# Row loads spread over down panels, half panels in mid tile, and a new order of loading and splitting at the first down panels

## What was changed

- The 36 row loads go out three at a time behind the loads of panel places 8 to 19 of the first tile, not all behind panel 4.
- The two half panels take places 6 and 7 of each tile instead of the last two; the panel of the highest features, full width, is last. The second tile's residual load goes behind place 6.
- At the end of the last unit, the weights of panels 0 and 1 are loaded earlier, and the weights and activations of panels 2 and 3 are loaded before the last activations are stored.
- In the last unit weights and activations of panels 0 and 1 are split separately, at other places in the order of ScalarE and VectorE.
- Between two tiles all eight residual additions come before the splitting of the next tile's panel 1; before, four came behind it.

```diff
@@ -81,6 +81,7 @@
 BANK_A, BANK_B, BANK_C, BANK_D, BANK_E, BANK_F, BANK_AD = range(7)
 RANK_BANK = (1, 2, 4, 0)
 NPAN = FT + 1
+HALF_AT = 6
 
 
 def at_step(st, u, e):
@@ -89,6 +90,14 @@
 
 def emptied(st, u, v):
     return u * 14 + (st * 14 * FT + v)
+
+
+def panel_of(at):
+    return at if at < HALF_AT else None if at < HALF_AT + 2 else at - 2
+
+
+def acts_before(at):
+    return at if at <= HALF_AT else at - 1
 
 
 def cut_count(st, u, i):
@@ -471,30 +480,32 @@
                 sp.wait_ge(ad_lo, u + st * FT)
                 load_down_ranks(st, u)
 
-            def load_down(n, tile):
-
-                m = tile * NPAN + n
-                if n < 2 and tile % 2 == 0:
+            def load_down(at, tile):
+
+                m, f = tile * NPAN + at, panel_of(at)
+                if at < 2 and tile % 2 == 0:
                     sp.wait_ge(op_lo, (tile // 2 + 1) * 7 * FT)
                 else:
                     sp.wait_ge(wd_lo, m - 1)
-                if n < FT - 1:
-                    sp.dma_start(wraw[:, m % 2], ins["wd"][n]).then_inc(wd_in[m % 2], 32)
+                if f is not None:
+                    sp.dma_start(wraw[:, m % 2], ins["wd"][f]).then_inc(wd_in[m % 2], 32)
                 else:
                     sp.dma_start(wraw[0:HALF, m % 2], ins["wdh"]).then_inc(wd_in[m % 2], 16)
-                    sp.dma_start(wraw[HALF:P, m % 2], lora_bd[tile // 2, tile % 2, n - FT + 1].rearrange(
+                    sp.dma_start(wraw[HALF:P, m % 2], lora_bd[tile // 2, tile % 2, at - HALF_AT].rearrange(
                         "r o w -> r (o w)")).then_inc(wd_in[m % 2], 16)
 
-            def load_acts(n, tile):
-
-                st, j = tile // 2, tile % 2
-                if n < 2 and j == 0:
+            def load_acts(at, tile):
+
+                if at == HALF_AT + 1:
+                    return
+                st, j, q = tile // 2, tile % 2, acts_before(at)
+                if at < 2 and j == 0:
                     sp.wait_ge(op_lo, (st + 1) * 7 * FT)
                 else:
-                    sp.wait_ge(ac_lo, tile * FT + n - 1)
-                block = n + 1 if n < FT - 1 else 0
+                    sp.wait_ge(ac_lo, tile * FT + q - 1)
+                block = 0 if at == HALF_AT else panel_of(at) + 1
                 sp.wait_ge(act_out, acts_out(st, block if block else FT))
-                sp.dma_start(raw[:, n % 2], acts[st, j, block]).then_inc(act_in[n % 2], 16)
+                sp.dma_start(raw[:, q % 2], acts[st, j, block]).then_inc(act_in[q % 2], 16)
 
             def load_residual(tile):
 
@@ -511,26 +522,25 @@
                     sp.wait_ge(td_part, 2 * st + j + 1)
                     sp.dma_start(acts[st, j, 0, HALF:P], tmp[HALF:P, j]).then_inc(act_out, 16)
 
-            def load_rows(st):
-
-                def rows(j, half, l):
+            def load_rows(st, l, part):
+
+                def stage(to, i, j, half):
                     b0 = st * SEQ + j * TB
-                    return xs[:, b0:b0 + TB, half * KH + l]
-
-                def stage(to, i, j, half):
-                    for l in range(KH):
-                        sp.dma_start(to[:, i, l].rearrange("p (b h) -> p b h", h=H),
-                                     rows(j, half, l)).then_inc(bop_in, 16)
-
-                stage(bhr, T2, 1, 0)
-                stage(bhr, T1, 0, 0)
-                stage(blr, B11, 0, 0)
-                stage(blr, B21, 0, 1)
-                stage(blr, B22, 1, 1)
-                stage(blr, T2, 1, 1)
-                stage(blr, T4, 0, 1)
-                stage(blr, T3, 1, 1)
-                stage(bhr, T3, 1, 0)
+                    sp.dma_start(to[:, i, l].rearrange("p (b h) -> p b h", h=H),
+                                 xs[:, b0:b0 + TB, half * KH + l]).then_inc(bop_in, 16)
+
+                if part == 0:
+                    stage(bhr, T2, 1, 0)
+                    stage(bhr, T1, 0, 0)
+                    stage(blr, B11, 0, 0)
+                if part == 1:
+                    stage(blr, B21, 0, 1)
+                    stage(blr, B22, 1, 1)
+                    stage(blr, T2, 1, 1)
+                if part == 2:
+                    stage(blr, T4, 0, 1)
+                    stage(blr, T3, 1, 1)
+                    stage(bhr, T3, 1, 0)
 
             sp.wait_ge(w_lo, before * WC + WC)
             sp.wait_ge(lora_out, GATHERED)
@@ -548,30 +558,34 @@
                 with sp.Fori(2, FT - 2) as one:
                     unit(st, one)
                     next_quarters(st, one)
-                unit(st, FT - 2)
+                store_acts(st, FT - 3)
+                next_ranks(st, FT - 2)
+                for at in range(2):
+                    load_down(at, 2 * st)
+                sp.wait_ge(ad_lo, (st + 1) * FT - 2)
+                load_down_ranks(st, FT - 2)
                 store_acts(st, FT - 2)
                 sp.wait_ge(ad_lo, (st + 1) * FT - 1)
                 load_down_ranks(st, FT - 1)
-                for n in range(2):
-                    load_down(n, 2 * st)
-                for n in range(2):
-                    load_acts(n, 2 * st)
+                for at in range(2):
+                    load_acts(at, 2 * st)
+                for at in range(2, 4):
+                    load_down(at, 2 * st)
+                    load_acts(at, 2 * st)
                 store_acts(st, FT - 1)
                 load_residual(2 * st)
-                for n in range(2, NPAN):
-                    load_down(n, 2 * st)
-                    if n < FT:
-                        load_acts(n, 2 * st)
-                    if n == 3:
-                        store_down_ranks(st)
+                store_down_ranks(st)
+                for at in range(4, NPAN):
+                    load_down(at, 2 * st)
+                    load_acts(at, 2 * st)
+                    if at == HALF_AT:
                         load_residual(2 * st + 1)
-                    if n == 4 and st == 0:
-                        load_rows(1)
-                for n in range(NPAN):
-                    load_down(n, 2 * st + 1)
-                    if n < FT:
-                        load_acts(n, 2 * st + 1)
-                    if n == 14 and st == 0:
+                    if 8 <= at < 20 and st == 0:
+                        load_rows(1, (at - 8) // 3, (at - 8) % 3)
+                for at in range(NPAN):
+                    load_down(at, 2 * st + 1)
+                    load_acts(at, 2 * st + 1)
+                    if at == 14 and st == 0:
                         sp.wait_ge(lora_out, 2 * GATHERED)
                         load_first(1)
 
@@ -812,7 +826,7 @@
                 if st == 0:
                     act.wait_ge(x_saved[1], 16)
                 else:
-                    act.wait_ge(panel_done, 2 * NPAN - 2)
+                    act.wait_ge(panel_done, 2 * NPAN - 1)
                 act.wait_ge(raw_in[2], st * FT * 16 + 16)
                 copy(oph[:, K0], raw[:, 2]).then_inc(op_hi, 3)
                 act.wait_ge(raw_in[3], st * FT * 16 + 16)
@@ -926,32 +940,44 @@
                 ranks_hi(st, u + 1)
                 act_t1(st, u)
 
-            def panel_hi(n, tile):
-
-                m = tile * NPAN + n
+            def weights_hi(at, tile):
+
+                m = tile * NPAN + at
                 act.wait_ge(wd_in[m % 2], (m // 2 + 1) * 32)
-                if n < 2 and tile % 2 == 0:
-                    act.wait_ge(unit_step, at_step(tile // 2, FT - 1, P6 if n == 0 else P5))
+                if at < 2 and tile % 2 == 0:
+                    act.wait_ge(unit_step, at_step(tile // 2, FT - 1, P6 if at == 0 else P5))
                 else:
                     act.wait_ge(panel_done, m - 1)
                 copy(wdh[:, m % 2], wraw[:, m % 2]).then_inc(wd_hi, 1)
-                if n == FT:
+
+            def acts_hi(at, tile):
+
+                if at == HALF_AT + 1:
                     return
-                act.wait_ge(act_in[n % 2], tile * FT // 2 * 16 + (n // 2 + 1) * 16)
-                if n < 2 and tile % 2 == 0:
-                    act.wait_ge(unit_step, at_step(tile // 2, FT - 1, P7 if n == 0 else P4))
-                copy(acb_h[:, n % 2], raw[:, n % 2]).then_inc(ac_hi, 1)
+                q = acts_before(at)
+                act.wait_ge(act_in[q % 2], tile * FT // 2 * 16 + (q // 2 + 1) * 16)
+                if at < 2 and tile % 2 == 0:
+                    act.wait_ge(unit_step, at_step(tile // 2, FT - 1, P7 if at == 0 else P4))
+                else:
+                    act.wait_ge(panel_done, tile * NPAN + at - 1)
+                copy(acb_h[:, q % 2], raw[:, q % 2]).then_inc(ac_hi, 1)
+
+            def panel_hi(at, tile):
+                weights_hi(at, tile)
+                acts_hi(at, tile)
 
             def last_unit(st):
 
                 u = FT - 1
                 copy_p1(st, u)
                 down_ranks_hi(st, u - 1, at_step(st, u - 1, AD))
-                panel_hi(0, 2 * st)
+                weights_hi(0, 2 * st)
                 gate_t0(st, u)
```

(72 more changed lines are left out.)

## The program it belongs to

```python
def lora_add(base, inp, A, B):
    Ab = A[layer_idx][lora_indices]
    Bb = B[layer_idx][lora_indices]
    t = jnp.einsum('bri,bni->bnr', Ab, inp)
    return base + jnp.einsum('bor,bnr->bno', Bb, t) * SCALE
gate = lora_add(jnp.einsum('bnh,fh->bnf', x, W_gate), x, A_gate, B_gate)   # F = 2752, H = 1024
up = lora_add(jnp.einsum('bnh,fh->bnf', x, W_up), x, A_up, B_up)
act = jax.nn.silu(gate) * up
down = lora_add(jnp.einsum('bnf,hf->bnh', act, W_down), act, A_down, B_down)
...
x = x + _L0_cond_ref(...)   # long convolution
x = x + _L1_cond_ref(...)   # matrix picked per sequence
x = x + _L2_cond_ref(...)   # matrix picked per sequence
x = x + _L3_cond_ref(...)   # the MLP above
```

## Where the time went without the edit

| | |
|---|---|
| time, median of 3 runs | 2274.89 us (2271.15 to 2275.08) |
| the profiled execution | 2274.16 us, its span 2272.5 us |
| TensorE matmuls (PE) | busy 2126.8 us, 94% |
| VectorE (DVE) | busy 1626.6 us, 72% |
| ScalarE (ACT) | busy 978.2 us, 43% |
| mean granted TensorE clock | 0.977 |

### Profiler output for the unedited kernel

One profiled execution on the slowest core, in us unless ns is written; L12 is line 12 of the kernel. 1 busy time (PEld: TensorE's weight loads), 2 busy tenths in 40 slices (PEclk: granted clock), 3 DMA queues, 4 the chain that ended last, 5 costly groups with the idle time before them and its releaser, 6 DMA issues.

```text
span 2272.5 us, 33796 instructions
## 1 busy us (share of the span) xinstructions
PE 2126.8 (94%) x10544; PEld 1800.9 (79%) x10544; DVE 1626.6 (72%) x2079; ACT 978.2 (43%) x1222; POOL 99.4 (4%) x167
## 2 busy tenths in 40 slices
PE   2998999999996999999998399999999999999998
PEld 2997888788885788888887288888888888878886
DVE  7777999899996878878785135648878888743433
ACT  2213778778774443434332024334333433322232
POOL 3211000000001330000000000000000000000000
PEclk9999999999998999999999699999999999999999
DMA  5999999989995664334335945443434333354543
GB/s 196 388 364 341 349 350 344 343 319 356 352 350 226 194 197 117 101 95 113 93 95 180 212 151 184 168 148 100 108 97 108 92 104 103 84 192 152 182 142 129
DMA packets 255810, 449.87 MB, mean 198 GB/s; under 512 B 147030, under 2 KB 147222, under 8 KB 234518
## 3 DMA queue, kind: packets, MB, share of 16 engines
q1 hardware_dynamic: 242198, 417.08, 55.4%
q0 software_dynamic: 11392, 32.01, 4.3%
q10 hardware_dynamic: 2176, 0.26, 0.1%
HBM read 409.13 MB, written 63.73 MB: 208 GB/s over the span
## 4 chain that ended last, share of the span: by engine, by line
PE 83%; DVE 7%; DMA 3%; SPq 2%; issue 2%; ACT 2%; DVEq 0%; POOL 0%; ACTq 0%; POOLq 0%
PE ps L1756 18%; PE ps L1757 18%; PE ps L1758 18%; PE ps L1717 6%; PE ps L1719 6%; PE ps L1718 6%; PE ps L1694 3%; SPq L522 2%; PE ps L1800 2%; PE ps L1801 2%; PE ps L1727 2%; DMA wraw<-in_wd 1%; DMA araw<-picked_a 1%; PE ps L1832 1%; PE ps L1833 1%
## 5 line engine op out<-in xcount | busy, mean ns | idle before, releaser
L1756 PE MATMUL ps<-bh,oph 128*128 128x512 f32 x1216 | 478.2, 393 | 9.6 <-ACT tmp L779 6.0
L1757 PE MATMUL ps<-bl,oph 128*128 128x512 f32 x1216 | 477.9, 393 | 0.0
L1758 PE MATMUL ps<-bh,opl 128*128 128x512 f32 x1216 | 476.2, 392 | 0.0
L1276 DVE TENSOR_TENSOR wl<-W,wh 128x2048 fp32r<-128x2048 f32 x160 | 362.8, 2287 | 29.8 <-ACT wh L727 29.3
L1337 DVE TENSOR_TENSOR wdl<-wraw,wdh 128x1024 fp32r<-128x1024 f32 x92 | 112.7, 1225 | 326.1 <-ACT wdh L779 326.0
L1340 DVE TENSOR_TENSOR tmp<-ps,tmp 128x512 f32<-128x512 f32 (+1 forms) x340 | 234.1, 689 | 136.7 <-PE ps L1801 75.0
L1756 PE MATMUL ps<-acb_h,wdh 128*128 128x512 f32 (+1 forms) x736 | 282.4, 384 | 47.2 <-DVE acb_l L1337 43.0
L727 ACT ACTIVATE wh<-W 128x2048 fp32r<-128x2048 f32 x160 | 302.1, 1911 | 37.9 <-DMA W<-in_w 32.7
L1757 PE MATMUL ps<-acb_l,wdh 128*128 128x512 f32 (+1 forms) x736 | 281.5, 382 | 0.0
L1758 PE MATMUL ps<-acb_h,wdl 128*128 128x512 f32 (+1 forms) x736 | 281.3, 382 | 0.0
L1756 PEld LDWEIGHTS ps<-bh,oph 128*128 128x128 f32 x1216 | 230.7, 190 | 55.5 <-DVE opl L1337 10.8
(11 more groups left out here) (204 smaller groups left out, 2840.9 us busy)
## 6 DMA issues: line engine op xcount, KB each, us to landing
W<-in_w SPq DMA_DIRECT2D x160, 1024.0 KB, 6.2
raw<-in_wgu SPq DMA_DIRECT2D x168, 256.0 KB, 2.7
wraw<-in_wd SPq DMA_DIRECT2D x84, 512.0 KB
toep<-kpad SPq DMA_DIRECT2D x32, 1024.0 KB, 9.2
lraw<-picked_b SPq DMA_DIRECT2D x88, 256.0 KB, 4.0
raw<-kept_acts SPq DMA_DIRECT2D x88, 256.0 KB, 3.4
kept_acts<-tmp SPq DMA_DIRECT2D x84, 256.0 KB, 2.2
picked_b<-in_lora_b POOLq DMA_DIRECT2D x32, 352.0 KB, 4.6
```

The costliest lines, as they stand in the source:

```text
L1276: V.tensor_tensor(out=wl[:, c], in0=W[:, c], in1=wh[:, c].bitcast(F32), op=ALU.subtract).then_inc(w_lo, 1)
L1756: mm(to, lhsT=wh, rhs=mh, start=start, stop=False)
L1757: mm(to, lhsT=wh, rhs=ml, start=False, stop=False)
L1758: return mm(to, lhsT=wl, rhs=mh, start=False, stop=stop)
```

## A guess before measuring

TensorE sets the time except where an operand is late. Gains of 36.3 + 1.5 + 8 + 4 + 1 less 3 make 48 us, from 2274.9 to 2227 us, 8 times in 10 between 2218 and 2242 us.

## On the chip

The edit saved 2.3% of the run time.

| | before | after |
|---|---|---|
| time, median of four executions | 2273.74 us (2271.15 to 2275.08) | 2219.77 us (2216.50 to 2223.47) |
| ratio | | 0.9766, 95% interval 0.9754 to 0.9779 |
| the profiled execution, its span | 2274.16 us, 2272.5 us | 2217.24 us, 2215.6 us |
| TensorE matmuls busy | 2126.8 us, 94% | 2118.8 us, 96% |
| mean granted TensorE clock | 0.977 | 0.990 |

The account below looks back on a forecast made before the run.

Parts of the forecast that it names:

- this wait, its cause and its size: First tile: SyncE issues all 36 row loads before the next weight panel; TensorE's wait goes, 36.3 us gained.
- 1.5 us for the slow restart: After the 36.3 us wait TensorE restarts at half clock, 12 matmuls where full clock holds 19; 1.5 us gained.
- the 3.9 us wait for panel 2: Panel 2's load now starts before the last stores; about 5 us with slow restart, 10 us in two halves, 8 counted.
- the 2.2 us wait for an addition: Rank step: a panel's splitting moves back; 3.7 us with slow restart, twice 7 us, 4 counted.
- the discount: Rank step: only 4 of 7 us counted, since the new order may expose other waits.
- The late panels: Twelve steps with three row loads leave SyncE about 1.6 us for two panel loads; a few late panels, 3 us lost.
- The half panels: In mid tile they need a whole weight panel's splitting in half the matmul time, as at the tile's end before; no change.
- additions that no longer trail at the kernel's end: Kernel's end: the last panel is full instead of half wide, so additions no longer trail the matmuls; 1 us gained.

## Afterwards

### Why the time fell by 54 us, and where the prediction was off

**The main cause** is the burst of row loads in SyncE's queue. Before, 36 loads of 256 KB, in pieces of 256 bytes, held the queue for 46 us behind panel 4 of the first tile of the down projection. The weights of panel 5 stood behind them, and TensorE waited 36.3 us for their split. With these loads spread three to a panel over twelve panels, and nothing else changed, the kernel took 2234.2 us against 2271.4 us: 37 us of the 54 us, and TensorE waited for nothing among them. With the burst left where it was but fetched in pieces of 2 KB, the queue was held for 22.7 us, the wait was 17.1 us and the kernel took 2255.9 us. The prediction had this wait, its cause and its size from the chain of waits, and that was right, and so was its 1.5 us for the slow restart behind it, which took about 1.6 us (seven matmuls 0.43 us apart and one 0.37 us, where full clock has 0.23 us).

**The order of the first loads.** The prediction gave the 3.9 us wait for panel 2 to a load that comes too late, behind the last stores, and counted 8 us for both halves with the slow restarts. With only the old load order put back, the changed kernel took 2227.6 us; between equal marks of the trace (the last unit of the first half and the last store) it was 6.3 us longer, or 7.9 us without a slow clock that only the changed kernel's trace happened to have elsewhere. The wait at panel 2 went from 1.8 to 4.0 us in the first half and from 1.7 to 3.8 us in the second, and the clock behind it fell to 0.50. The mechanism and the size were right. But the prediction let the whole wait go, and 1.8 us of it stays: in the changed kernel the splitting of panel 2 waits for TensorE (1227.46 us, released by a matmul), not for a load.

**The order of splitting.** The prediction named the 2.2 us wait for an addition that VectorE reached only after splitting panel 1, and counted 4 of the 7 us it had worked out, since the new order might expose other waits. With only the old splitting order put back, the trace was 7.6 us longer between equal marks, the time 2227.0 us. 6.5 us of that are the rank step with its restart; most of the rest is a 2.1 us wait for a half panel's weights. The new order itself exposed no wait above the 1.8 us for panel 2, so this term was counted 3.6 us too small, and the discount was wrong.

**The late panels.** The prediction took off 3 us because three row issues of 1.15 us leave SyncE little time in a panel, which it put at 5.1 us. A full panel takes 5.44 us (24 matmuls 0.227 us apart; 19 in 4.00 us was too many, as matmuls cut by the ends of the stretch are counted in), and the three issues with the panel's own loads take 5.9 us a round in the changed kernel. There the queue indeed runs without a pause, and TensorE waits four times, 2.6 us in all. But that step was incomplete: with the spread alone the same loads made no panel late. There the panel loads were issued 5.44 us apart to the end, and each spent 0.37 us in the queue at first and 1.04 us at last: the panels are loaded two places ahead, and that lead took up what the loads ran over. With the half panels at the tile's end and all else changed, the queue ran without a pause too, 5.63 us a round, and no panel was late either. So late panels came only with the half panels in mid tile, and the prediction's 3 us was near the mark for another reason than its own.

**The half panels.** Here a step failed. The prediction counted no change for moving the two half panels to mid tile, since the splitting of half panels was there before at the tile's end, and 1 us for additions that no longer trail at the kernel's end. With the half panels put back at the end, the changed kernel took 2219.2 us, the same time, but by two effects that cancel. In mid tile they gain 2.2 us in the last two tiles: there is no wait of 1.0 us for free banks between them, and the end is about 1.2 us shorter, near the predicted 1 us. And they lose 4.5 us from there back to the first down panels, nearly all of it in the first two tiles, where the rows are loaded: every split of weights among them was then released by a load, where with the half panels last it was released by TensorE. The likely reason, argued and not tried by itself: two half panels are two places in the load order but last only one panel's 5.44 us on TensorE, so just before the row loads start, the lead is 5.4 us shorter, and twelve rounds of 5.9 us against 5.44 us need about as much (12 x 0.46 = 5.5 us). Why a round takes 5.9 us there and 5.63 us with the half panels last stays open. With loads of the same size in pieces of 2 KB the loss was gone too, 5.0 us between the marks, though the medians, 2217.0 and 2219.8 us, are too close to show it.

**The order of the additions.** The prediction has no term for it, and it was not tried by itself. Between the two tiles of each half TensorE waited twice for the additions before, 2.1 us in all, and once, 1.0 us, with the half panels last and the new order. By these waits the new order is worth about 1.1 us in each half, an estimate.

**The sum.** Between equal marks of the traces, from the last unit of the first half to the last store, the changed kernel is 52.2 us shorter than before. The spread added alone gave 40.5 us there, but 3.1 us of that is slow clock that the trace before has behind two short waits and the other has not, behind the same waits; so the spread is worth 37.4 us. The loads are 7.9 us, the splitting 7.6 us, the half panels with the end -2.3 us, the additions an estimated 2.2 us: 52.8 us. The closeness to 52.2 us is partly luck: each trace is one execution, a slow stretch of 1.6 us comes and goes between executions, and the spread was added to the old kernel where the others were taken from the new one. The prediction's 48 us is 4 us short: 2.6 us too little for the spread (it took off late panels), 3.6 us too little for the splitting, nothing for the additions, 2.2 us, and 3.3 us too much for the half panels with the end; these come to 0.6 us more than the whole, as above. The misses cancelled in part, and that is why the total came close.

**The price of small pieces.** Over the whole burst the DMA engines moved 239 GB/s with 256-byte pieces (218 GB/s in its middle) and 394 GB/s with as many bytes in 2 KB pieces. The Trainium skill, "DMA: Bandwidth & Descriptors", section "Why small descriptors are slow (HBM only)", gives a 256-byte piece a fixed cost of 3 cycles on top of 8. An estimate from that page is a rate lower by about a quarter; the runs show it lower by 39%, and the measurement decides. The 2 KB loads also read other blocks, which was not tried apart.

### What to carry to other kernels

A load that nobody needs soon can still be the most expensive one, if it stands in program order ahead of one that is needed: look for one line that fills the chain of a DMA queue, and spread it over the steps. Count the lead of a double-buffered load in time and not in steps: short steps just ahead of a stretch of heavy loading spend that lead. And a wait on TensorE can cost more than its length, as the clock may be slow behind it: look at the clock behind each wait in the trace, and do not call a difference of one such slow stretch (1.6 us here) real from one trace of each kernel.

### What was unexpected of the hardware

- The slow restart does not follow every short wait. The same 2.2 us wait in the same code was followed by a clock of 0.64 and 0.51 in the kernel before and by 1.00 in the first half of the kernel with the spread alone; the stretch from the last unit to the down ranks took 28.21 us with it and 26.63 us without, 1.6 us. In the second half of that same execution it took 28.21 us again. A wait of 2.5 us in the first unit of the second half was followed by a clock of 0.50 before and by 1.00 with the spread alone. Right behind the waits of 1.7 to 1.8 us for panel 2 the clock stayed at 1.00, and behind those of 2.5 to 4.0 us for panel 2 it fell to 0.50 (the level of 1.2 GHz) in every trace. At that level matmuls of 512 columns started 0.43 us apart, at full clock 0.227 us. The Trainium skill, "TensorE: Matmul & The Clock Gate", section "Wait — 56ns, not 53.3ns?", gives 426.7 and 215.7 ns for these; the trace agrees at the low level and is 5% longer at the high one.
- The time that a load spends in SyncE's queue is not a fixed price of the queue. A row load of 256 KB in pieces of 256 bytes took 0.53 us as the first or second of three and 2.3 to 4.1 us as the third, and mostly 1.15 us in the long burst; a load of 256 KB in pieces of 2 KB took about 0.44 us as the third of three and 0.55 us in the burst. What was already with the DMA engines decides, as I read it: a price per issue read from a burst holds for the burst.
